# A recommendation tower's interaction in products of four samples, with its chain spread over quarter steps and a scaling on the Pool

## The chip, the cores and the metric

The kernel runs on one core of one Trainium2 chip. The metric is the device time of one execution, in microseconds. The kernel before took 757.4 us, the median of three runs (755.79 to 758.29).

## The reference

A batch of 2048 samples has 26 sparse features each (rows of 64 numbers from 26 tables) and 256 dense numbers. Cut to what matters:

```python
e = stack([tbl_f[ids[:, f]] for f in range(26)], axis=1)      # 2048 x 26 x 64
x = layer_norm(dense_t @ Wd.T, gd, bd)                        # 2048 x 128
y = layer_norm(einsum('bnd,ed->bne', e, Ws), gs, bs)          # 2048 x 26 x 128
y = layer_norm(einsum('bne,pn->bep', y, Wsi), gsi, bsi)       # 2048 x 128 x 32
T = concatenate([x[:, None, :], swapaxes(y, 1, 2)], axis=1)   # 33 vectors of 128 per sample
Z = einsum('bnd,bmd->bnm', T, T)                              # the interaction
z = layer_norm(Z[:, TRIL_I, TRIL_J] @ Wl.T, gl, bl) * mask    # 528 -> 512, 384 in use
h = maximum(concatenate([z, dense_t], 1) @ W_top1 + b_top1, 0)
h = maximum(h @ W_top2 + b_top2, 0)
out = h @ W_top3                                              # 2048 x 1
```

All data are float32. The interaction needs, for every sample, the products of its own 33 vectors with each other, and nothing across samples.

## The kernel before, in words

**Tiling.** The samples are worked in 16 tiles of 128. A tile's 128 x 26 rows lie as 13 chunks of 128 partitions with two halves of 64 numbers each. A tile is cut into four quarter steps (`w` counts them, 64 in all, and 8 more for what trails). A quarter has 4, 3, 3 and 3 chunks and 32 samples.

**Gathers.** The Pool (GpSimd) runs `gather` (L532 to L551). For each chunk it adds the first row of each feature's table to two columns of ids (L545), waits for that addition (L547), and issues two indirect DMAs that fetch 128 rows of 64 numbers each (L549). The rows are double buffered by tile. Tiles 4 to 13 run in a register loop. The other engines are written out over `w`.

**A quarter step**, for quarter `w`. TensorE transposes the rows (L617). ScalarE copies the transposes out of PSUM (L801). TensorE multiplies them with a Gram matrix (L623). VectorE multiplies that with the rows (L382), into the buffer `scaled`, and sums it (L391), which gives each row's variance. ScalarE takes the root (L809), VectorE the reciprocal (L400), and VectorE scales the rows into `scaled` (L407). TensorE mixes the 26 features into 32 (L634, in windows of a few samples, into one PSUM bank, the 32 numbers of a sample next to each other). ScalarE and VectorE split the result into a high part and a rest (L818, L417). TensorE projects both (L643, L644). VectorE adds a bias (L425). In the next quarter step ScalarE squares (L787), VectorE sums over 32 (L435), ScalarE takes the root (L793), VectorE the reciprocal (L442), and VectorE scales into `r_vec` (L450).

**Interaction** (`interact`, L647). `r_vec` holds per sample 35 vectors, next to each other: ones, x, the 32 of y, a zero. Each sample has one product: 32 stationary columns (its y) and 35 moving ones. Four samples take the four groups of 32 array columns, so that their results stand in four groups of 32 partitions. ScalarE copies the 280 results per partition of a quarter to `zs` (L825). Per tile SP writes `zs` to DRAM (L514, one DMA) and reads it back in seven pieces as `zd`, with samples as columns (L520).

**Linear and top layers.** `zd` is the stationary operand of five products per tile (L670), read in steps of five floats. Then come a layer norm on ScalarE and VectorE, a transposition (L677), and three layers (L690, L701, L708) with ScalarE's bias and relu between them. They trail one to two tiles behind.

**Order.** Each engine executes its list in the written order; semaphores are the only ties between engines. TensorE's order in a quarter step is: transpose, parts of the top layers, Gram product, parts of the layers or the linear product, mix of the same quarter, interaction of the quarter before, projection of the same quarter.

Of the kernel before, what the change touches and what calls it, by code (L numbers as in the profile page):

```python
# [58 lines left out]
STAGES = QUARTERS + 2 * BANKS  # L59
ZQUADS = SPB * 2 // QUAD  # L60
Z_MOVES = len(PLACES) * 16
Z_OUT = 1 * 16
# [24 lines left out]
def block_rows(k):  # L87
    return PLACES[k][0], PROJ - PLACES[k][1]

# [8 lines left out]
def tower(nc, io):  # L98
    with ExitStack() as ctx:
# [50 lines left out]
        ids = [sb(f"ids{i}", [P, 2 * CHUNKS], I32) for i in range(2)]  # L150
# [13 lines left out]
        r_vec = sb("r_vec", [P, QUADS, QUAD, ITEMS])  # L164
        zs = sb("zs", [P, BLOCKS, QUADS, STEPS])
# [20 lines left out]
        ids_seen = sem("ids_seen")  # L186
# [58 lines left out]
        def over_tiles(eng, body):  # L245

            body(0, 0, True, True, False, False)  # L250
            body(1, 1, True, True, True, False)
            body(2, 0, True, True, True, True)
            body(3, 1, True, True, True, True)
            with eng.Fori(2, TILES // 2 - 1) as i:
                body(i * 2, 0, True, True, True, True)
                body(i * 2 + 1, 1, True, True, True, True)
            body(TILES - 2, 0, True, True, True, True)
            body(TILES - 1, 1, False, True, True, True)
            body(TILES, 0, False, False, True, True)
            body(TILES + 1, 1, False, False, False, True)  # L260


        @block.vector
        def _(dve):
# [51 lines left out]
            step(v.memset(r_vec[:, :, :, ONE:X], 1.0))  # L316
            step(v.memset(r_vec[:, :, :, PAD:ITEMS], 0.0))
# [58 lines left out]
            def square_form(k):  # L376
                t, q = divmod(k, BANKS)
                dve.wait_ge(gram_done, k + 1)
                if t:
                    dve.wait_ge(mix_done, min(k - 2, BANKS * t))  # L380
                a, b = GROUPS[q][0], GROUPS[q][-1] + 1
                v.tensor_tensor(scaled[:, a:b, :], bank_g[:, 0:(b - a) * P].rearrange("p (c n) -> p c n", n=P),  # L382
                                rows[t % 2][:, a:b, :], ALU.mult).then_inc(quad_done, 1)

            def row_mean_square(k):
# [5 lines left out]
                v.tensor_reduce(row_var[:, 2 * a:2 * b], scaled[:, a:b, :].rearrange("p c (a d) -> p (c a) d", d=D),  # L391
                                AX_X, ALU.add).then_inc(var_done, 1)

            def row_reciprocal(k):
                t, q = divmod(k, BANKS)
                dve.wait_ge(row_std_done, k + 1)
                if t:
                    dve.wait_ge(rows_scaled, k - 3)
# [3 lines left out]
            def scale_rows(k):  # L402
                t, q = divmod(k, BANKS)
                dve.wait_ge(rstd_done, k + 1)
                dve.wait_ge(var_done, k + 1)
                a, b = GROUPS[q][0], GROUPS[q][-1] + 1
                v.tensor_tensor(scaled[:, a:b, :].rearrange("p c (a d) -> p (c a) d", d=D),  # L407
                                rows[t % 2][:, a:b, :].rearrange("p c (a d) -> p (c a) d", d=D),
                                row_r[:, 2 * a:2 * b].rearrange("p (n o) -> p n o", o=1)
                                .broadcast_to([P, 2 * (b - a), D]), ALU.mult).then_inc(rows_scaled, 1)  # L410
# [9 lines left out]
            def keep_y(k, blk):  # L420
                dve.wait_ge(y_done, 2 * k + blk + 1)
                if k >= 2:
# [3 lines left out]
                    y[:, k % 2, blk, :].rearrange("e (s p) -> e s p", p=PROJ),  # L426
                    bank_y[blk][:].rearrange("e (s p) -> e s p", p=PROJ),
                    y_bias[:].rearrange("e (o p) -> e o p", o=1).broadcast_to([P, SPB, PROJ]),
                    ALU.add).then_inc(y_kept, 1)

            def y_mean_square(k):
# [3 lines left out]
                v.tensor_reduce(y_var[:, k % BANKS, :], y_sq[:, k % 2, :, :].rearrange("e a (s p) -> e (a s) p", p=PROJ),  # L435
# [8 lines left out]
            def y_scale(k, blk):  # L444
                q = k % BANKS
                dve.wait_ge(y_r_done, k + 1)
                if k >= BANKS:
                    dve.wait_ge(z_done, k - 3)
                quad = (2 * q + blk) * (SPB // QUAD)
# [570 lines left out]
```

## Time and profile before

| what | value |
|---|---|
| median of three runs | 757.4 us |
| profiled execution | 755.85 us |
| its span in the trace | 754.0 us |
| granted TensorE clock, mean over the span | 0.93 |
| TensorE products busy | 570.0 us, 76% |
| TensorE weight loads busy | 440.9 us, 58% |
| VectorE busy | 501.4 us, 67% |
| ScalarE busy | 333.1 us, 44% |
| Pool busy | 459.0 us, 61% |

The span goes from the first to the last instruction of one profiled execution. Busy time is the time in which at least one instruction of that engine runs; products and weight loads of TensorE overlap each other. Instructions that only issue a DMA or handle a semaphore don't count as busy. The granted clock is a share of TensorE's full speed.

### The profile page before, as it was taken

Reading aid. Unit: us, or ns where it says so; the run is one execution under the profiler, and the core shown is the slowest. Engines: PE = TensorE matmul, PEld = TensorE weight load, DVE = VectorE, ACT = ScalarE, POOL = GpSimd, SP = SyncE. Lnnn points to the kernel's source line nnn. Section 1 sums busy time; section 2 is a strip of 40 time slices with the busy share of each in tenths; the row PEclk is TensorE's granted clock in tenths of the full one; section 3 lists DMA queues with packets and bytes.
Section 4 is the critical chain, followed back from the end, with each engine's and each line's share of the span. In section 5 each row is a group of like instructions: output and inputs, shape, how many; then the busy total and the mean of one; then the engine's idle time right before and its main releaser. Section 6 shows DMA issues by size and latency. Waiting matters only on the chain.

```text
span 754.0 us, 18142 instructions
## 1 busy us (share of the span) xinstructions
PE 570.0 (76%) x6783; PEld 440.9 (58%) x6783; DVE 501.4 (67%) x837; ACT 333.1 (44%) x791; POOL 459.0 (61%) x628
## 2 busy tenths in 40 slices
PE   3576767777878787878777886788778777778866
PEld 3444545656566665756565755667466666656565
DVE  3757677777777777777767675766776676767710
ACT  0325535454445445444544453444443453444422
POOL 5666666666666666666666666666666666666200
PEclk9767879999999999999999998989999999999989
DMA  8310121212121211112121211212121111212010
GB/s 302 118 22 20 21 68 20 71 21 69 20 70 20 68 24 50 37 20 70 21 69 21 69 21 25 63 23 68 20 69 22 51 39 20 71 21 68 11 49 0
DMA packets 27202, 36.43 MB, mean 48 GB/s; under 512 B 8917, under 2 KB 17775, under 8 KB 26607
## 3 DMA queue, kind: packets, MB, share of 16 engines
q0 software_dynamic: 13312, 13.66, 9.4%
q1 hardware_dynamic: 13808, 21.65, 8.4%
q8 instruction: 54, 0.88, 0.5%
q14 instruction: 28, 0.23, 0.1%
HBM read 26.09 MB, written 9.18 MB: 47 GB/s over the span
## 4 chain that ended last, share of the span: by engine, by line
POOL 48%; issue 42%; PE 4%; DMA 1%; POOLq 1%; DVE 1%; ACT 1%; SPq 0%; DVEq 0%; ACTq 0%
POOL rows L549 41%; POOL ids L545 7%; PE bank_d L690 1%; PE bank_z L670 1%; DMA zx<-zs 1%; POOLq L547 1%; PE bank_z L701 1%; POOLq L548 0%; PE bank_a L634 0%; DMA rows<-in_table,ids 0%; DMA row_base<-in_row_base 0%; SPq L520 0%; PE bank_z L623 0%; DMA zd<-zx 0%; DVE y L425 0%
## 5 line engine op out<-in xcount | busy, mean ns | idle before, releaser
L549 POOL DMA_INDIRECT rows<-in_table,ids x416 | 407.1, 979 | 237.6 <-POOL ids L545 165.9
L417 DVE TENSOR_TENSOR mixed<-bank_a,mixed 64x512 fp32r<-64x512 f32 x128 | 88.1, 688 | 91.7 <-ACT mixed L818 88.1
L818 ACT CAST mixed<-bank_a 64x512 fp32r<-64x512 f32 x128 | 74.2, 580 | 132.9 <-PE bank_a L634 131.3
L634 PE MATMUL bank_a<-wsi_b,scaled 128*128 128x192 f32 (+3 forms) x512 | 92.3, 326 | 46.4 <-DVE scaled L407 46.4
L634 PEld LDWEIGHTS bank_a<-wsi_b,scaled 128*128 128x128 f32 x512 | 80.1, 199 | 77.6 <-DVE scaled L407 77.0
L623 PE MATMUL bank_z<-gram,rows_t 128*128 128x128 f32 x416 | 72.2, 320 | 50.2 <-ACT rows_t L801 50.0
L435 DVE TENSOR_REDUCE y_var<-y_sq 128x32 f32<-128x1024 f32 x64 | 78.1, 1220 | 44.5 <-ACT y_sq L787 44.5
L787 ACT ACTIVATE y_sq<-y 128x512 f32<-128x512 f32 x128 | 80.6, 630 | 60.2 <-DVE y L425 53.6
L623 PEld LDWEIGHTS bank_z<-gram,rows_t 128*128 128x128 f32 x416 | 60.4, 220 | 63.8 <-ACT rows_t L801 63.8
L450 DVE TENSOR_TENSOR r_vec<-y,y_r 128x512 f32<-128x512 f32 x128 | 88.0, 688 | 2.2
L670 PE MATMUL bank_z<-wl,zd 128*128 128x512 f32 x160 | 77.6, 616 | 3.1 <-DMA zd<-zx 3.1
L382 DVE TENSOR_TENSOR scaled<-bank_z,rows 128x512 f32<-128x512 f32 (+1 forms) x64 | 37.8, 591 | 44.6 <-PE bank_z L623 41.0
L690 PE MATMUL bank_d<-z_t,w 128*128 128x128 f32 x384 | 62.6, 307 | 2.2 <-ACT z_t L862 2.2
L643 PE MATMUL bank_b<-mixed,proj_hi 128*128 128x512 f32 x64 | 33.0, 515 | 37.2 <-DVE mixed L417 37.2
L809 ACT ACTIVATE row_std<-row_var,eps 128x8 f32<-128x8 f32 (+1 forms) x64 | 19.2, 300 | 92.8 <-DVE row_var L391 91.1
L657 PE MATMUL bank_z<-r_vec 128*32 128x35 f32 x4096 | 58.6, 204 | 0.4
L690 PEld LDWEIGHTS bank_d<-z_t,w 128*128 128x128 f32 x384 | 57.1, 223 | 2.7 <-issue 2.7
L545 POOL TENSOR_TENSOR ids<-ids_all,row_base 128x2 int32<-128x2 int32 x208 | 51.8, 249 | 7.4 <-DMA row_base<-in_row_base 3.2
L657 PEld LDWEIGHTS bank_z<-r_vec 128*32 128x32 f32 x4096 | 47.9, 112 | 11.8 <-issue 4.5
L670 PEld LDWEIGHTS bank_z<-wl,zd 128*128 128x128 f32 x160 | 45.3, 302 | 16.0 <-DMA zd<-zx 3.3
L617 PE MATMUL bank_z<-ident,rows 128*128 128x128 f32 x208 | 36.7, 293 | 20.7 <-DMA rows<-in_table,ids 18.3
L425 DVE TENSOR_TENSOR y<-bank_b,y_bias 128x512 f32<-128x512 f32 x64 | 44.3, 692 | 8.0 <-PE bank_b L644 1.9
(106 smaller groups left out, 743.0 us busy)
## 6 DMA issues: line engine op xcount, KB each, us to landing
zx<-zs SPq DMA_DIRECT2D x16, 560.0 KB, 3.2
rows<-in_table,ids POOLq DMA_INDIRECT x416, 2.5
dense_t<-in_dense_t SPq DMA_DIRECT2D x1, 2048.0 KB, 8.6
wl<-in_wl SPq DMA_DIRECT2D x1, 1280.0 KB, 13.1
w<-in_w SPq DMA_DIRECT2D x1, 1280.0 KB, 16.0
zd<-zx SPq DMA_DIRECT2D x16, 80.0 KB
wsi_b<-in_wsi_b SPq DMA_DIRECT2D x1, 1248.0 KB, 11.3
zd<-zx SPq DMA_DIRECT2D x16, 70.0 KB
```

The source lines that it names most:

```text
L417: v.tensor_tensor(mixed[other, k % 2, blk, :], bank_m[own, :], mixed[own, k % 2, blk, :].bitcast(F32), ALU.subtract).then_inc(mix_lo, 1)
L435: v.tensor_reduce(y_var[:, k % BANKS, :], y_sq[:, k % 2, :, :].rearrange("e a (s p) -> e (a s) p", p=PROJ), AX_X, ALU.add).then_inc(y_var_ ...
L450: ins = v.tensor_tensor(r_vec[:, quad:quad + SPB // QUAD, :, Y0:PAD], y[:, k % 2, blk, :].rearrange("e (g s p) -> e g s p", g=SPB // QUAD, ...
L545: nc.gpsimd.tensor_tensor(ids[par][:, n:n + 2], ids_all[:, bass.ds(t * (2 * CHUNKS) + n, 2)], row_base[:, n:n + 2], ALU.add).then_inc(ids_ ...
L549: nc.gpsimd.indirect_dma_start(rows[par][:, c, D * blk:D * (blk + 1)], None, io["table"], bass.IndirectOffsetOnAxis(ap=ids[par][:, n:n + 1 ...
L623: mm = pe.matmul(bank_g[:, n * P:(n + 1) * P], rows_t[:, c, :], gram[:], start=True, stop=True)
L634: mm = pe.matmul(bank_m[:, o:o + num * PROJ], scaled[:, c, :], wsi_b[:, w0:w0 + num, :], start=(n == 0), stop=(n == len(wins) - 1), skip_g ...
L657: mm = pe.matmul(bank_i[PROJ * s:PROJ * (s + 1), n * ITEMS:(n + 1) * ITEMS], own[:, Y0:PAD], own, start=True, stop=True)
L670: mm = pe.matmul(bank_l, zd[:, :, s], wl[:, s, :], start=(s == 0), stop=(s == STEPS - 1))
L690: mm = pe.matmul(bank_d[:, k * TILE:(k + 1) * TILE], w1[:, c, k * P:(k + 1) * P], z_t[:, c, :] if c < 3 else dense[c - 3], start=(c == 0), ...
L787: nc.scalar.activation(y_sq[:, k % 2, blk, :], y[:, k % 2, blk, :], ACT.Square).then_inc(y_squared, 1)
L818: nc.scalar.copy(mixed[own, k % 2, blk, :], bank_m[own, :]).then_inc(mix_hi, 1)
```

## The change

1. **Interaction.** `r_vec` is laid out as blocks of 16 samples, with the 35 vectors of a block as the outer and the samples as the inner index. One product takes four samples at once: stationary are their 32 y vectors (128 columns), moving are all their 35 (140 columns), both read in steps of four floats. The result holds all 16 pairs of samples; the four own pairs are picked when `zs` is written to DRAM, in four DMAs. A quarter has 8 products, in batches of 3, 3 and 2 through one PSUM bank, with a copy by ScalarE after each batch.
2. **Layout on the way there.** The mix writes its PSUM bank with the sample as the inner index, in steps of 16 floats. VectorE's sum over 32 reads in steps of 16 floats.
3. **Chain over quarter steps.** The mix and the projection of a quarter run two quarter steps after its transposition (`LAG_M`), the bias, squares and sums three (`LAG_Y`), the scaling and the interaction four (`LAG_R`). The linear product of a tile starts 10 quarter steps after its first transposition; the layers follow at fixed distances. The dense part of the first layer is a step of its own.
4. **Pool.** All tiles are written out. The addition for a chunk is issued one chunk ahead of its gathers. The Pool scales the rows, one chunk in front of each two gathers, seven chunks behind; VectorE's scaling goes. The row variance uses a small buffer of its own, `quad`.

The diff, cut to its core (in the parts left out, indices and semaphore counts follow the same changes):

```diff
-STAGES = QUARTERS + 2 * BANKS
+STAGES = QUARTERS + 4 * BANKS
+LAG_M, LAG_Y, LAG_R = 2, 3, 4
+LINEAR, DENSE = 10, 11
+SCALE_LAG = (CHUNKS + 1) // 2
+ZBATCH = [3, 3, 2]
+ZCOLS = QUAD * ITEMS
-Z_OUT = 1 * 16
+Z_OUT = QUAD * 16
+def due(w, first):
+    return (w - first) % BANKS == 0 and 0 <= tile_of(w, first) < TILES
-        r_vec = sb("r_vec", [P, QUADS, QUAD, ITEMS])
-        zs = sb("zs", [P, BLOCKS, QUADS, STEPS])
+        r_vec = sb("r_vec", [P, 2 * BANKS, ITEMS, SPB])
+        zs = sb("zs", [P, QUAD, BLOCKS, QUADS, STEPS])
...
-                v.tensor_reduce(y_var[:, k % BANKS, :], y_sq[:, k % 2, :, :].rearrange("e a (s p) -> e (a s) p", p=PROJ),
+                v.tensor_reduce(y_var[:, k % BANKS, :].rearrange("e (a s) -> e a s", a=2),
+                                y_sq[:, k % 2, :, :].rearrange("e a (p s) -> e a s p", p=PROJ),
...
+                if LAG_R <= w < QUARTERS + LAG_R:
+                    y_reciprocal(w - LAG_R)
+                    y_scale(w - LAG_R, 0)
+                    y_scale(w - LAG_R, 1)
+                if LAG_Y <= w < QUARTERS + LAG_Y:
+                    keep_y(w - LAG_Y, 0)
+                    keep_y(w - LAG_Y, 1)
                 if w < QUARTERS:
                     square_form(w)
                     row_mean_square(w)
+                if due(w, LINEAR + 2):
+                    linear_reciprocal(tile_of(w, LINEAR + 2))
+                if LAG_M <= w < QUARTERS + LAG_M:
+                    keep_low(w - LAG_M, 0)
+                    keep_low(w - LAG_M, 1)
+                if LAG_Y <= w < QUARTERS + LAG_Y:
+                    y_mean_square(w - LAG_Y)
                 if w < QUARTERS:
                     row_reciprocal(w)
-                    scale_rows(w)
...
-                sp.dma_start(zx.rearrange("j p k g i -> (j p) k g i"), zs[:]).then_inc(z_out, 16)
+                for j in range(QUAD):
+                    sp.dma_start(zx[j], zs[j:P:QUAD, j, :, :, :]).then_inc(z_out, 16)
...
+            def add_base(m):
+                n = m % (2 * CHUNKS)
+                nc.gpsimd.tensor_tensor(ids_all[:, m:m + 2], ids_all[:, m:m + 2], row_base[:, n:n + 2], ALU.add)\
+                    .then_inc(ids_ready, 1)
+            def scale_chunk(i):
+                t, c = divmod(i, CHUNKS)
+                q = group_of(c)
+                if c == GROUPS[q][0]:
+                    pool.wait_ge(rstd_done, BANKS * t + q + 1)
+                    if t:
+                        pool.wait_ge(mix_done, min(BANKS * (t - 1) + q + 2, BANKS * t))
+                nc.gpsimd.tensor_tensor(scaled[:, c, :].rearrange("p (a d) -> p a d", d=D),
+                                        rows[t % 2][:, c, :].rearrange("p (a d) -> p a d", d=D),
+                                        row_r[:, 2 * c:2 * c + 2].rearrange("p (n o) -> p n o", o=1)
+                                        .broadcast_to([P, 2, D]), ALU.mult).then_inc(rows_scaled, 1)
+            add_base(0)
+            for i in range(ALL_CHUNKS + SCALE_LAG):
+                if i >= SCALE_LAG:
+                    scale_chunk(i - SCALE_LAG)
+                if i < ALL_CHUNKS:
+                    t, c = divmod(i, CHUNKS)
+                    q = group_of(c)
+                    if i + 1 < ALL_CHUNKS:
+                        add_base(2 * i + 2)
+                    if t >= 2:
+                        if c == GROUPS[q][0]:
+                            pool.wait_ge(gathered[t % 2][q], (t // 2) * (32 * len(GROUPS[q])))
+                        pool.wait_ge(rows_scaled, i - 2 * CHUNKS + 1)
+                    pool.wait_ge(ids_ready, i + 1)
+                    for blk in range(2):
...
-                    o = (s0 - q * SPB) * PROJ
-                    mm = pe.matmul(bank_m[:, o:o + num * PROJ], scaled[:, c, :], wsi_b[:, w0:w0 + num, :],
+                    o = s0 - q * SPB
+                    mm = pe.matmul(bank_m[:].rearrange("e (p s) -> e s p", p=PROJ)[:, o:o + num, :], scaled[:, c, :], wsi_b[:, w0:w0 + num, :],
...
-                for n in range(ZQUADS):
-                    for s in range(QUAD):
-                        own = r_vec[:, ZQUADS * q + n, s, :]
-                        mm = pe.matmul(bank_i[PROJ * s:PROJ * (s + 1), n * ITEMS:(n + 1) * ITEMS],
-                                       own[:, Y0:PAD], own, start=True, stop=True)
+                first = sum(ZBATCH[:batch])
+                for n in range(ZBATCH[batch]):
+                    blk, g = divmod(first + n, SPB // QUAD)
+                    items = r_vec[:, 2 * q + blk, :, :].rearrange("e i s -> e (i s)")
+                    mm = pe.matmul(bank_i[:, n * ZCOLS:(n + 1) * ZCOLS], items[:, Y0 * SPB + g:PAD * SPB:QUAD],
+                                   items[:, g::QUAD], start=True, stop=True)
...
```

TensorE's order in a quarter step becomes: transpose `w`, mix `w-2`, Gram product `w`, first batch of the interaction `w-4`, layers and linear product as due, second batch, projection `w-2`, third batch, dense part of the first layer as due. ScalarE's order: copy of the third batch of the step before, copy of the transposes, high parts and squares in turn, relus, copy of the first batch, root of the rows, scaling of z, copy of the second batch, root of y, sum of x, root and copy of the linear part.

## Rows read from the trace of the kernel before

**Rows 1.** The page: busy time of each engine, and the chain that ended last, by engine.

```profile
PE 570.0 (76%) x6783; PEld 440.9 (58%) x6783; DVE 501.4 (67%) x837; ACT 333.1 (44%) x791; POOL 459.0 (61%) x628
...
POOL 48%; issue 42%; PE 4%; DMA 1%; POOLq 1%; DVE 1%; ACT 1%; SPq 0%; DVEq 0%; ACTq 0%
```

**Rows 2.** Pool timeline: start us, us, engine, line, operation [idle before <-releaser].

```profile
301.86 0.20 POOL L545 TENSOR_TENSOR ids<-ids_all,row_base 128x2 int32<-128x2 int32 x1
302.87 0.96 POOL L549 DMA_INDIRECT rows<-in_table,ids  x1 [0.81 <-POOL ids L545]
304.13 0.95 POOL L549 DMA_INDIRECT rows<-in_table,ids  x1 [0.30 <-issue]
305.10 0.50 POOL L545 TENSOR_TENSOR ids<-ids_all,row_base 128x2 int32<-128x2 int32 x1
```

**Rows 3.** Pool's waits: who waited for whom, us in total, times, longest.

```profile
POOL rows L549 <- POOL ids L545: 165.9, 205, 0.9
```

**Rows 4.** Busy us by engine in two steady tiles and the last 50 us.

```profile
core 0: us, PE busy (x) PEld busy (x) DVE busy (x) ACT busy (x) POOL busy (x), PEclk, DMA share, GB/s
...
371.50:413.70 42.20, 33.57 (x416) 25.94 (x416) 28.80 (x48) 19.18 (x45) 28.09 (x39) 0.96 0.17 42
...
413.70:455.80 42.10, 33.77 (x418) 25.69 (x416) 30.36 (x51) 20.20 (x47) 26.91 (x36) 0.96 0.17 43
...
704.00:754.00 50.00, 35.46 (x299) 27.74 (x299) 12.91 (x22) 14.73 (x40) 0.27 (x1) 0.90 0.06 20
```

**Rows 5.** Chain of waits near 302 us: start us, us, what.

```profile
302.12 0.76 issue
...
303.27 0.86 issue
```

**Rows 6.** VectorE by shape: busy us, mean ns of one, idle before.

```profile
L435 DVE TENSOR_REDUCE y_var<-y_sq 128x32 f32<-128x1024 f32 x64 | 78.1, 1220 | 44.5 <-ACT y_sq L787 44.5
...
L286 DVE TENSOR_TENSOR gs_row<-ws_t,gs_row 128x128 f32<-128x128 f32 x1 | 0.3, 292 | 0.0
```

**Rows 7.** DMA issues: operation, count, size, median us to landing.

```profile
zx<-zs SPq DMA_DIRECT2D x16, 560.0 KB, 3.2
...
rows<-in_table,ids POOLq DMA_INDIRECT x416, 2.5
```

**Rows 8.** Interaction products in one tile (329 to 371.2 us), by shape.

```profile
L657 PE MATMUL bank_z<-r_vec 128*32 128x35 f32 x256 | 4.0, 201 | 0.1
```

**Rows 9.** Single lines' weight loads: duration ns min/median/max, first and last start, shape.

```profile
L708 PEld LDWEIGHTS bank_z<-h,w x64: 78/83/84, 157.3 to 751.5; 128*1 128x1 f32 x64
...
L657 PEld LDWEIGHTS bank_z<-r_vec x4096: 105/109/165, 56.8 to 723.1; 128*32 128x32 f32 x196
...
L591 PEld LDWEIGHTS bank_z<-wl,fold_w x10: 137/138/234, 50.3 to 54.7; 128*65 128x65 f32 x10
...
L701 PEld LDWEIGHTS bank_z<-h,w x256: 186/192/338, 147.2 to 750.2; 128*128 128x128 f32 x128
...
L670 PEld LDWEIGHTS bank_z<-wl,zd x160: 295/298/319, 109.4 to 736.9; 128*128 128x128 f32 x160
```

**Rows 10.** Timeline: sixteen weight loads of the second layer in a row.

```profile
350.85 1.87 PEld L701 LDWEIGHTS bank_z<-h,w 128*128 128x128 f32 x16
```

**Rows 11.** ScalarE by shape: a copy in runs, a copy in steps.

```profile
L825 ACT COPY zs<-bank_z 128x280 f32<-128x280 f32 x64 | 25.0, 390 | 6.3 <-PE bank_z L657 4.7
...
L840 ACT COPY zd<-sum_x 1x128 f32<-1x128 f32 x16 | 6.8, 424 | 0.4
```

**Rows 12.** TensorE timeline: the loop's first transposes.

```profile
33.24 1.12 PE L617 MATMUL bank_z<-ident,rows 128*128 128x128 f32 x4 [2.22 <-DVE x_t L334]
```

**Rows 13.** TensorE by shape: products done once.

```profile
L598 PE MATMUL bank_z<-x_t,ones 128*128 128x512 f32 x8 | 6.8, 944 | 0.0
...
L591 PE MATMUL bank_z<-wl,fold_w 128*65 128x512 f32 x10 | 4.6, 608 | 0.0
...
L607 PE MATMUL bank_z<-cols,w 128*128 128x1 f32 x24 | 2.7, 247 | 0.0
```

More of the change, by code:

```diff
@@ L147, in tower @@
         sum_x = sb("sum_x", [P, B])
-        ids = [sb(f"ids{i}", [P, 2 * CHUNKS], I32) for i in range(2)]
+        quad = sb("quad", [P, 4, 2 * D])
         rows = [sb(f"rows{i}", [P, CHUNKS, 2 * D]) for i in range(2)]
@@ L243, in tower @@
         block = ctx.enter_context(nc.Block())
[L245 to L260, printed above, removed]
         @block.vector
@@ L485, in _ @@
                     top_weights()
-                if q == 3 and 1 <= tile <= TILES:
-                    linear_reciprocal(tile - 1)
-                if new:
-                    keep_low(w, 0)
-                    keep_low(w, 1)
-                    keep_y(w, 0)
-                    keep_y(w, 1)
         @block.sync
@@ L711, in _ @@
             for w in range(STAGES):
[L712 to L715 removed]
+                if w < QUARTERS:
                     turn(w)
[L717 to L723 removed]
+                if LAG_M <= w < QUARTERS + LAG_M:
+                    mix(w - LAG_M)
+                if w < QUARTERS:
                     gram_product(w)
+                if LAG_R <= w < QUARTERS + LAG_R:
+                    interact(w - LAG_R, 0)
                 if w < 4:
@@ L730, in _ @@
                     fold_bl()
-                if top and q == 0:
-                    first_layer(tile - 2, range(0, 2))
-                if top and q == 1:
-                    first_layer(tile - 2, range(2, 4))
-                if 1 <= tile <= TILES and q == 2:
-                    linear(tile - 1, range(0, 2))
-                if 1 <= tile <= TILES and q == 3:
-                    linear(tile - 1, range(2, STEPS))
-                if new:
-                    mix(w)
-                if old:
-                    interact(w - 1)
-                if new:
-                    project(w)
+                if due(w, LINEAR + 2):
+                    turn_z(tile_of(w, LINEAR + 2))
+                if due(w, LINEAR + 3):
+                    first_layer(tile_of(w, LINEAR + 3))
+                if due(w, LINEAR + 5):
+                    second_layer(tile_of(w, LINEAR + 5))
+                if due(w, LINEAR + 6):
+                    third_layer(tile_of(w, LINEAR + 6))
+                if due(w, LINEAR):
+                    linear(tile_of(w, LINEAR), range(0, 3))
+                if due(w, LINEAR + 1):
+                    linear(tile_of(w, LINEAR + 1), range(3, STEPS))
+                if LAG_R <= w < QUARTERS + LAG_R:
+                    interact(w - LAG_R, 1)
+                if LAG_M <= w < QUARTERS + LAG_M:
+                    project(w - LAG_M)
+                if LAG_R <= w < QUARTERS + LAG_R:
+                    interact(w - LAG_R, 2)
+                if due(w, DENSE):
+                    first_dense(tile_of(w, DENSE))
         @block.scalar
```

224 lines of the change are left out of this document (95 added, 129 removed).

## The prediction

> **What bounds the kernel now.** I read the page's busy line and its chain that ended last, then the Pool's waits and its timeline, then the busy time of all engines over single tiles, then single lines of TensorE. The chain is the Pool: 48% of the span in its gathers and additions and 42% in "issue" [rows 1]. One cycle of a chunk (add two row numbers, gather, gather) starts at 301.86 and the next at 305.10, so 3.24 us [rows 2]. In it the Pool stands 0.81 us between the addition and the first gather; this is the largest wait of that engine, 165.9 us over 205 cycles [rows 3]. 13 such cycles are 42.1 us, and a tile takes 42.1 to 42.2 us in the steady part [rows 4]: the gathers set the pace there. But TensorE is busy for 33.6 of those 42.2 us, so it has 8.6 us of slack per tile and no more. VectorE (30.4) and ScalarE (20.2) have more.
>
> **What the change does, part by part.**
>
> *Pool.* The addition for a chunk is made one cycle ahead, so a gather no longer waits for the addition just before it. What fills the 0.81 us is 0.76 us of "issue" that begins when the addition is over; before the second gather 0.86 us of the same kind runs while the first gather still executes [rows 5]. So issue overlaps execution when nothing has to be waited for. A cycle then holds the step from first to second gather (304.13 - 302.87 = 1.26), the second gather (0.95), the addition (0.20) and the new scaling, with three small gaps of 0.03. The scaling (128x128, two inputs) isn't in the trace on this engine. Lower end: the Pool's own addition of two elements, 0.20. Upper end: the addition of 0.50 in rows 2 plus VectorE's 128x128 product, 0.29 [rows 6], 0.79. I take 0.20 + 0.29 = 0.49, the fixed part from this engine and the elements from the nearest shape. Cycle: 1.26 + 0.95 + 0.20 + 0.49 + 0.09 = 2.99 us (2.70 to 3.29), or 38.9 us per tile (35.1 to 42.8). For the elements there is a price in the Trainium skill, GPSIMD Engine Reference, section 3.1: about 2.6 cycles per element for two inputs, from which I estimate 0.28 us and nearly the same cycle; no trace here shows it.
>
> The scaling also adds a wait: it needs VectorE's reciprocal of that group, and behind it on the Pool stand the gathers seven chunks on, for which the transposes two quarter steps later wait. With three cycles (9.0) and a landing of 2.5 us [rows 7] that loop has 11.5 us on the Pool's side in two quarter steps. The quarter steps I come to are 11.4 us long, which leaves 11 us for transposes, squares and root: covered.
>
> *TensorE.* The interaction now makes 8 products per quarter step, with 128 stationary and 140 moving columns, in place of 32 small ones. A product is two instructions: 4096 records over 64 steps are 64 for 32 products. So 256 instructions and 4.0 us per tile go [rows 8], and 64 instructions come. Both operands are read in steps of 4 floats (16 bytes), because the sample is the inner index of the new layout. What such a step costs can be read from weight loads [rows 9]: 1, 32, 65 and 128 contiguous columns take 83, 109, 138 and 192 ns, a straight line of 83 ns and 0.86 ns per column. The linear product loads zd in steps of 5 floats: 298 ns for 128 columns, 215 above the fixed part, 1.7 ns per column. A load in which no two floats lie near each other runs at half rate. Contiguous loads and products overlap fully: 16 of the second layer follow each other every 0.117 us [rows 10]. So per new instruction: 0.128 us if the step is free (0.117 x 140/128); 0.215 if the load alone is halved; 0.24 if the moving side is too (140 x 1.7 ns); 0.45 if the two didn't overlap. I take 0.22, the load's row, since 16 and 20 bytes are both one float to a stretch of 16 bytes. Per tile 64 x 0.22 = 14.1 us. TensorE's tile becomes 33.6 - 4.0 + 14.1 = 43.7 us: more than the Pool's 38.9 and than the 42.1 of now.
>
> The Trainium skill, SBUF — State Buffer, section on Door 1 (the note on cachelines), says that each access to a new 16-byte line pays, but also gives 4 fp32 as the step that is still free. By its first half the row of zd carries over, and the sum stays; by its second half the step of this change is just free, and the time is that of the first rival. The trace has a step of 5 floats only, which agrees with both.
>
> The mix now writes PSUM in steps of 16 floats. No product here does that. Lower end 0; upper end, halved like the load: 78 windows of 32 columns, twice, are 4992 columns per tile, which at 0.86 ns more is 4.3 us. I take 0, because a float32 column already takes two periods of 2.4 GHz (0.86 ns); the 4.3 is a rival.
>
> *Waits of TensorE.* The interaction goes through one bank of 512 columns in three batches, so the second and third wait for ScalarE's copy of the one before. Between them stand linear, layer or projection products, which cover it in three quarter steps of four. In the fourth the transposes of z come between, and they wait for ScalarE's scaling of z, queued behind the first batch's copy: some 2 us per tile (0, if all is early, to 6, most of today's 8.6 of idle time).
>
> *ScalarE and VectorE.* The copy of 280 elements (0.39) [rows 11] becomes 1120 elements in three: 1.6 us by the same rate; 3.7 by the 424 ns that 128 strided writes take. Per tile 20.2 - 1.6 + 6.2 = 24.8 (or 33): below 43.7. VectorE loses the scaling of rows; its reduction of 1.22 us [rows 6] now reads in steps, doubled at worst: 30.4 + 4.9 is still below. SP issues four copies of zs where it issued one (3.2 us to landing) [rows 7]; that is off the path until the last tile, where up to 1 us.
>
> *Sum, for the span.* First transpose of the loop at 33.2 [rows 12]. 16 tiles x 43.7 = 699.2. Products done once inside the loop: 6.8 + 4.6 + 2.7 = 14.1 [rows 13]. Idle TensorE in the end part: 50.0 - 35.5 = 14.5 in the last 50 us [rows 4], kept, since the chain of transfer, linear product and three layers at the end stays; 15 with the extra copies. Waits 16 x 2 = 32. Together 793.5. The profiled execution took 755.85 for a span of 754.0, and the median of the runs is 1.55 above it: 793.5 + 3.4 = 797 us.
>
> **The rivals.**
>
> *Faster: a step of 16 bytes is read at full rate.* Interaction 64 x 0.128 = 8.2, TensorE's tile 37.8, below the Pool's 38.9. Then the Pool's cycle and its loop with the reciprocal set the pace: 33.2 + 16 x 38.9 + 14.1 + 15 + some 16 of waits = 701, + 3.4: 704 us. It decides from the point where an interaction instruction takes less than 0.18 us: (754 - 33.2 - 14.1 - 15 - 32)/16 = 41.2 per tile, less 29.6, over 64. For it: the trace shows no step of exactly 16 bytes. Against: zd's loads.
>
> *Faster by a little: all of TensorE's waits go, and with denser work its clock stays up.* The granted clock was 0.96 in these tiles [rows 4], with short stretches at the lower of its two levels. 43.7 x 0.96 = 42.0 per tile, 33.2 + 671 + 14.1 + 15 + 3.4 = 737. Against: the transposes of z wait by the order of the program.
>
> *Slower: the mix's writes are halved too.* 16 x 4.3 = 69 more: 866 us. The Trainium skill, Advanced Engine Details and Errata, PSUM Cachelines, states it: any access to PSUM that isn't contiguous significantly slows matmuls. No trace here shows it; by that rule the time is this rival's.
>
> *Slower: the change doesn't free the gathers.* If the 0.81 us stays, a cycle is 3.24 + 0.49 + 0.03 = 3.76, and 208 are 782; with the 50 us after the last gather 832, + 3.4: 835. Against: issue before the second gather overlaps execution.
>
> **How the numbers follow.** Likeliest (TensorE bound, strided interaction): 0.5, own range 765 to 830. First rival 0.20, second 0.08, third 0.15, fourth 0.07. The range 700 to 866 takes in half of the first and of the third rival and leaves under 0.2 out. A measurement of this kernel tells about 0.3% from no change. Faster: 0.20 + 0.07 of the others = 0.27; same 0.03; slower 0.70.
>
> **What would show it.** In the profile after: interaction instructions as 64 per tile, with weight loads near 300 ns (192 would be the first rival) and a spacing near 0.22 us; TensorE busy over 85% of the span; the chain of waits on TensorE, not the Pool; Pool cycles with no 0.8 us before the first gather, and a scaling of about 0.5 us, but stalls before scalings, which wait for VectorE's reciprocal; mix products with the spacing of now (a doubled one is the third rival). The prediction is wrong if those loads take 192 ns, if TensorE still stands idle for 8 us of each tile, or if the chain stays on the Pool.

## The result and the profile after

The changed kernel takes 793.7 us (median of nine runs, 790.5 to 796.8) where the kernel before takes 757.1 (ten runs): 1.048 times as long, with an interval of 1.046 to 1.050. The prediction was 797. The profiled execution took 795.4 us, its span is 793.5, and the mean granted clock is 0.94.

The page's busy line and its chain that ended last, by engine:

```profile
PE 720.6 (91%) x3711; PEld 643.7 (81%) x3711; DVE 514.0 (65%) x773; ACT 381.0 (48%) x919; POOL 551.4 (69%) x836
...
PE 72%; POOL 10%; ACT 7%; issue 5%; DMA 2%; DVE 2%; SPq 1%; ACTq 0%; POOLq 0%; DVEq 0%
```

Against [rows 1] the chain has moved from the Pool (90% with its "issue") to TensorE. TensorE has 3072 fewer instructions and is busy for 150.6 us more.

Two steady tiles (columns as in [rows 4]):

```profile
373.88:417.77 43.89, 42.22 (x226) 38.21 (x225) 30.19 (x46) 22.66 (x54) 35.49 (x55) 0.96 0.18 42
417.77:461.69 43.92, 42.25 (x226) 38.41 (x225) 30.51 (x46) 22.67 (x54) 34.88 (x53) 0.96 0.17 41
```

Of 43.9 us TensorE is busy for 42.2; of 42.2 before it was busy for 33.6. The granted clock is 0.96 in both. The busy time comes from the interaction. Its weight loads (durations: min/median/max; first and last start), its products on the page, and then six of each in a row on the two timelines of TensorE:

```profile
L653 PEld LDWEIGHTS bank_z<-r_vec x1024: 307/310/337, 75.2 to 763.5; 128*128 128x128 f32 x171
```

```profile
L653 PE MATMUL bank_z<-r_vec 128*128 128x140 f32 x1024 | 306.3, 445 | 6.1 <-ACT zs L827 4.8
```

```profile
407.21 1.78 PE L653 MATMUL bank_z<-r_vec 128*128 128x140 f32 x6
408.81 0.40 PE L701 MATMUL bank_z<-h,w 128*128 128x128 f32 x2
```

```profile
407.10 1.52 PEld L653 LDWEIGHTS bank_z<-r_vec 128*128 128x128 f32 x6
```

A load of 128 columns takes 310 ns where one of contiguous columns takes 192 [rows 9]. By the loads one instruction comes every 0.24 us (1.52 less the last load's 0.31, over five steps), by the products every 0.27 (408.81 - 407.21, over six). At 0.25, 64 of them are some 16 us per tile, against 4.0 before [rows 8]. (The page's busy time of the line, 306.3 us or 19.1 per tile, also counts the time in which its last products run beside those of the next line.)

One cycle of the Pool, and its waits (us in total, times, longest):

```profile
400.95 0.41 POOL L524 TENSOR_TENSOR scaled<-rows,row_r 128x128 f32<-128x128 f32 x1
401.31 0.20 POOL L514 TENSOR_TENSOR ids_all<-ids_all,row_base 128x2 int32<-128x2 int32 x1
401.66 0.98 POOL L545 DMA_INDIRECT rows<-in_table,ids_all  x1 [0.15 <-issue]
402.95 0.95 POOL L545 DMA_INDIRECT rows<-in_table,ids_all  x1 [0.30 <-issue]
403.91 0.41 POOL L524 TENSOR_TENSOR scaled<-rows,row_r 128x128 f32<-128x128 f32 x1
```

```profile
POOL rows L545 <- issue: 73.5, 273, 0.3
POOL scaled L524 <- DVE row_r L394: 66.3, 19, 15.8
```

The cycle is 403.91 - 400.95 = 2.96 us, against 3.24 [rows 2]: the gap of 0.81 in front of the first gather is 0.15, and the scaling costs 0.41. So the Pool did get faster, and hardly matters in the steady tiles any more: now it waits for VectorE's reciprocals, which hang on TensorE's transposes and Gram products.

Where the 39.5 us of span come from is read from the first transposes of a tile. Of after, tiles 0, 1 and 15, then of before, tiles 1 and 15 (tile 0 is [rows 12]):

```profile
33.20 1.11 PE L611 MATMUL bank_z<-ident,rows 128*128 128x128 f32 x4 [2.23 <-DVE x_t L328]
...
70.64 0.69 PE L611 MATMUL bank_z<-ident,rows 128*128 128x128 f32 x2 [6.39 <-DMA rows<-in_table,ids_all]
...
680.63 0.60 PE L611 MATMUL bank_z<-ident,rows 128*128 128x128 f32 x4
```

```profile
83.01 0.38 PE L617 MATMUL bank_z<-ident,rows 128*128 128x128 f32 x2
...
674.67 0.66 PE L617 MATMUL bank_z<-ident,rows 128*128 128x128 f32 x4 [1.92 <-DMA rows<-in_table,ids]
```

| stretch | before | after | difference |
|---|---|---|---|
| tile 0 | 49.8 | 37.4 | -12.4 |
| tiles 1 to 14 | 591.7 (42.3 each) | 610.0 (43.6 each) | +18.3 |
| from tile 15's transposes to the end | 79.3 | 112.9 | +33.6 |

With the longer chain a tile's own mix and interaction come later: the first tile gets shorter by that, and the end longer.

### The profile page after: what moved, and what is told of

Its sections match the earlier page's. It is cut to its first block, busy times and chain, and to the rows that moved or that the text cites. A ratio compares the mean times of both kernels' runs of the same rounds, so it can differ in the third digit from the quotient of the medians.

```text
span 793.5 us, 11962 instructions
## 1 busy us (share of the span) xinstructions
PE 720.6 (91%) x3711; PEld 643.7 (81%) x3711; DVE 514.0 (65%) x773; ACT 381.0 (48%) x919; POOL 551.4 (69%) x836
## 4 chain that ended last, share of the span: by engine, by line
PE 72%; POOL 10%; ACT 7%; issue 5%; DMA 2%; DVE 2%; SPq 1%; ACTq 0%; POOLq 0%; DVEq 0%
PE bank_z L653 28%; PE bank_z L666 9%; PE bank_a L628 8%; POOL rows L545 8%; PE bank_d L691 5%; PE bank_z L617 4%; PE bank_z L701 4%; PE bank_d L683 3%; PE bank_z L611 3%; PE bank_b L637 2%; POOL scaled L524 2%; ACT y_sq L788 2%; PE bank_b L638 2%; PE bank_c L637 2%; PE bank_c L638 2%
## 5 line engine op out<-in xcount | busy, mean ns | idle before, releaser
L545 POOL DMA_INDIRECT rows<-in_table,ids_all x416 | 414.1, 995 | 95.4 <-issue 73.5
L653 PE MATMUL bank_z<-r_vec 128*128 128x140 f32 x1024 | 306.3, 445 | 6.1 <-ACT zs L827 4.8
L653 PEld LDWEIGHTS bank_z<-r_vec 128*128 128x128 f32 x1024 | 263.8, 316 | 30.0 <-ACT zs L827 11.5
L827 ACT COPY zs<-bank_z 128x420 f32<-128x420 f32 (+1 forms) x192 | 93.2, 486 | 266.3 <-PE bank_z L653 265.6
L524 POOL TENSOR_TENSOR scaled<-rows,row_r 128x128 f32<-128x128 f32 x208 | 93.5, 450 | 69.8 <-DVE row_r L394 66.3
L419 DVE TENSOR_REDUCE y_var<-y_sq 128x32 f32<-128x1024 f32 x64 | 121.2, 1894 | 2.6 <-ACT y_sq L788 0.7
L376 DVE TENSOR_TENSOR quad<-bank_z,rows 128x512 f32<-128x512 f32 (+1 forms) x64 | 37.8, 591 | 74.6 <-PE bank_z L617 74.2
L514 POOL TENSOR_TENSOR ids_all<-ids_all,row_base 128x2 int32<-128x2 int32 x208 | 53.3, 257 | 3.2 <-DMA row_base<-in_row_base 3.1
L802 ACT COPY rows_t<-bank_z 128x512 f32<-128x512 f32 (+1 forms) x64 | 32.4, 506 | 48.0 <-PE bank_z L611 47.9
L611 PEld LDWEIGHTS bank_z<-ident,rows 128*128 128x128 f32 x208 | 29.1, 157 | 24.4 <-DMA rows<-in_table,ids_all 16.7
```

The lines of the kernel that those rows point to most:

```text
L419: v.tensor_reduce(y_var[:, k % BANKS, :].rearrange("e (a s) -> e a s", a=2), y_sq[:, k % 2, :, :].rearrange("e a (p s) -> e a s p", p=PROJ ...
L524: nc.gpsimd.tensor_tensor(scaled[:, c, :].rearrange("p (a d) -> p a d", d=D), rows[t % 2][:, c, :].rearrange("p (a d) -> p a d", d=D), row ...
L545: nc.gpsimd.indirect_dma_start(rows[t % 2][:, c, D * blk:D * (blk + 1)], None, io["table"], bass.IndirectOffsetOnAxis(ap=ids_all[:, m:m + ...
L611: mm = pe.transpose(bank_t[:, n * P:(n + 1) * P], rows[t % 2][:, c, :], ident[:])
L653: mm = pe.matmul(bank_i[:, n * ZCOLS:(n + 1) * ZCOLS], items[:, Y0 * SPB + g:PAD * SPB:QUAD], items[:, g::QUAD], start=True, stop=True)
L827: nc.scalar.copy(zs[:, :, :, first:first + n, :], bank_i[:, 0:n * ZCOLS].rearrange("p (g k i j) -> p j k g i", g=n, k=BLOCKS, j=QUAD))\
```

## The experiments

Ratios are to the kernel before, run again beside them (756.2 to 756.8 us), each with its interval. "Spacing" is the time from one interaction instruction to the next.

### Is it the step of the reads, and on which side?

Three kernels change only the columns that the interaction reads: on both sides, the stationary alone, the moving alone. Shapes and counts stay, but the columns are those of other samples, so these kernels leave out the products that are wanted.

```diff
-    mm = pe.matmul(..., items[:, Y0 * SPB + g:PAD * SPB:QUAD],
-                   items[:, g::QUAD], start=True, stop=True)
+    mm = pe.matmul(..., items[:, 32 + g * P:32 + (g + 1) * P],            # both, and the load alone
+                   items[:, g * ZCOLS:(g + 1) * ZCOLS], start=True, stop=True)   # both, and the moving alone
```

> The changed kernel, but the interaction reads 128 neighbouring stationary and 140 neighbouring moving columns in place of every fourth (so it multiplies other samples' columns; counts and shapes stay). Theory (the step of 16 bytes halves both reads of TensorE): weight loads fall from 310 to about 192 ns, the spacing of interaction instructions from 0.25 to about 0.13 us, TensorE's work per tile by 64 x 0.12 = 7.7 us from 42.2 to some 34.5; then the Pool's cycle of 2.96 us a chunk, 38.5 us a tile, sets the pace in place of 43.9, and the time falls by 14 x 5.4 plus some 10 in the end part, to 705 to 720 us. Rival (a product of 128 x 140 float32 with accumulating copies costs 0.25 us in any layout, or the waits on ScalarE's copies set the pace): spacing stays above 0.2, time 780 to 795.

> Only the stationary columns are read in a run; the moving ones stay every fourth. Theory (both reads are halved, and each alone sets some 0.22 to 0.24 us): weight loads 192 ns, but spacing still 0.23 to 0.25, time 785 to 796. Rival (only the weight load is slowed by the step): spacing 0.13 and a time as with both in runs, 705 to 720.

> Only the moving columns are read in a run; the stationary ones stay every fourth. Theory (both reads are halved): weight loads stay at 310 ns, spacing 0.22 (the load alone), so 64 x 0.03 = 2 us a tile less, 755 to 785. Rival (only the moving read is slowed): spacing 0.13, 705 to 720.

Both: 755.3 us, 1.000 (0.997 to 1.004). The load alone: 781.7, 1.035 (1.030 to 1.040). The moving side alone: 770.0, 1.019 (1.015 to 1.024). Loads and a row of six, for the three in this order (the granted clock is 1.00 in all three rows):

```profile
L653 PEld LDWEIGHTS bank_z<-r_vec x1024: 186/190/338, 74.6 to 723.7; 128*128 128x128 f32 x171
```

```profile
414.95 0.78 PEld L653 LDWEIGHTS bank_z<-r_vec 128*128 128x128 f32 x6
```

```profile
L653 PEld LDWEIGHTS bank_z<-r_vec x1024: 186/208/333, 74.5 to 748.4; 128*128 128x128 f32 x171
```

```profile
422.93 1.30 PEld L653 LDWEIGHTS bank_z<-r_vec 128*128 128x128 f32 x6
```

```profile
L653 PEld LDWEIGHTS bank_z<-r_vec x1024: 307/329/338, 75.1 to 739.2; 128*128 128x128 f32 x171
```

```profile
418.44 1.48 PEld L653 LDWEIGHTS bank_z<-r_vec 128*128 128x128 f32 x6
```

With the load in runs its duration falls to nearly the contiguous one, and yet six still take 1.30 us, a spacing of 0.22: the moving side alone holds the pace down. With the moving side in runs the load alone does (0.23). Only with both does a row of six fall to 0.78, a spacing of 0.12. The products tell the same: from the first of six to the start of the next line's product it is 1.60 us in the changed kernel, 1.47 with the load in runs, 1.41 with the moving side in runs, 0.72 with both. So each side reads at about half rate by itself, and together they cost hardly more than one: a load of 310 ns fits into a spacing of 0.24 because each begins before the one before it has ended. The 770.0 lies in its range; the 781.7 falls 3 us below its own. The expected 705 to 720 for both in runs was missed by 35 us, though the loads did what was expected. The chain of that kernel shows what took over:

```profile
POOL 65%; issue 17%; PE 9%; DMA 3%; DVE 2%; ACT 2%; SPq 1%; POOLq 1%; DVEq 0%; ACTq 0%
```

### From which step on?

Here both sides read every second float, of other columns.

```diff
+    mm = pe.matmul(..., items[:, 64 * g:64 * g + 2 * P:2],
+                   items[:, 64 * g:64 * g + 2 * ZCOLS:2], start=True, stop=True)
```

> The changed kernel with both operands of the interaction read in steps of 2 floats in place of 4 (other samples' columns are multiplied; counts and shapes stay). Theory (what halves the reads is that no two floats read one after the other lie in the same 16 bytes): two floats lie in each, so loads take 192 ns, spacing 0.12 to 0.13, and the time is that of operands in runs, 750 to 760. Rival (any step over one float halves the rate): loads 298 to 310 ns, spacing 0.25, 788 to 797.

753.4 us, 0.997 (0.994 to 0.999).

```profile
L653 PEld LDWEIGHTS bank_z<-r_vec x1024: 192/195/336, 75.4 to 721.6; 128*128 128x128 f32 x171
```

Six of them in a row:

```profile
417.02 0.82 PEld L653 LDWEIGHTS bank_z<-r_vec 128*128 128x128 f32 x6
```

195 ns, against 190 contiguous and 310 in steps of four, and 0.82 us for six: two floats of each 16 bytes are read at nearly full rate, one of them at half. The time is in the expected range. A step of three floats was not run.

### The same interaction, with its samples next to each other

This computes all that the changed kernel does. `r_vec` holds groups of four samples, so that both operands are contiguous; VectorE writes the groups.

```diff
-    r_vec = sb("r_vec", [P, 2 * BANKS, ITEMS, SPB])
+    r_vec = sb("r_vec", [P, 2 * BANKS, SPB // QUAD, ITEMS, QUAD])
...
-    mm = pe.matmul(..., items[:, Y0 * SPB + g:PAD * SPB:QUAD], items[:, g::QUAD], ...)
+    mm = pe.matmul(..., items[:, Y0 * QUAD:PAD * QUAD], items[:, 0:ZCOLS], ...)
```

> The changed kernel with the four samples of a product next to each other in r_vec, so that both operands are runs and each product still takes its own four samples; VectorE writes r_vec in runs of 128. Theory: as with both in runs, 705 to 720 us, faster than the kernel before by 5 to 7%; VectorE's scaling reads in runs of 4 and may take up to 1.2 us in place of 0.75, which its slack covers. Rival (other waits set the pace): 780 to 795.

754.5 us, 0.999 (0.996 to 1.001): not distinguishable from before, and some 35 us above what was expected here too. The loads are back at 190 ns and TensorE is busy for 596 us, 125 less than in the changed kernel, but only 42 of the span went. TensorE's products as a list and its largest wait (us, times, longest):

```profile
L654 PE MATMUL bank_z<-r_vec 128*128 128x140 f32 x1024 | 166.4, 298 | 13.8 <-ACT zs L828 9.7 <-DVE r_vec L434 3.1
```

```profile
PE bank_z L612 <- DMA rows<-in_table,ids_all: 77.6, 45, 5.8
```

TensorE now waits for rows: the Pool is the bound, with the scaling in its list. From 200 to 500 us its instructions are (busy, mean ns, idle before):

```profile
L546 POOL DMA_INDIRECT rows<-in_table,ids_all x189 | 186.9, 989 | 43.3 <-issue 31.4 <-POOL ids_all L515 10.5
L525 POOL TENSOR_TENSOR scaled<-rows,row_r 128x128 f32<-128x128 f32 x95 | 41.5, 437 | 10.2 <-DVE row_r L394 8.5
L515 POOL TENSOR_TENSOR ids_all<-ids_all,row_base 128x2 int32<-128x2 int32 x95 | 22.8, 240 | 0.0
```

95 cycles in 300 us are 3.16 us each, not 2.96: additions 0.24 for 0.20, scaling 0.44 for 0.41, and 0.11 of waiting for reciprocals. (Part of the stretching goes with VectorE's products; see the last section.)

### The old interaction in the new chain

After's chain and Pool, with before's interaction, layouts and single copy.

```diff
-    ZBATCH = [3, 3, 2]
+    ZBATCH = [8]
...
+    for n in range(ZQUADS):
+        for s in range(QUAD):
+            own = r_vec[:, ZQUADS * q + n, s, :]
+            mm = pe.matmul(bank_i[PROJ * s:PROJ * (s + 1), n * ITEMS:(n + 1) * ITEMS],
+                           own[:, Y0:PAD], own, start=True, stop=True)
```

> The changed kernel with the interaction, the layout and the single copy of zs of the kernel before; chain over quarter steps and Pool as changed. In the version with quads in runs the Pool was the bound: 2.96 us a chunk undisturbed, a start that waits 15.8 us for the first reciprocal, and scalings and gathers stretched now and then. Theory (the Pool with its scaling bounds as soon as TensorE's reads are in runs): TensorE has 4 us a tile less still, and the time stays where that version was, 745 to 757. Rival (TensorE and its waits on ScalarE's copies still set the pace there): 700 to 735.

738.8 us, 0.976 (0.971 to 0.980): below the range of the theory and above its rival's. The chain is the Pool's again:

```profile
POOL 61%; issue 17%; PE 11%; DMA 4%; DVE 2%; ACT 2%; POOLq 1%; SPq 1%; DVEq 0%; ACTq 0%
```

Its tiles take 41.3 us, those of the kernel with runs 41.5; what is gained lies in the end part, 90.1 us from tile 15's transposes against 100.6. So with the Pool as the bound, four samples per product or one makes no difference in the steady part. The granted clock of this run was 0.88, against 0.94 with runs; whether that lengthens its time was not tested.

### What the scaling costs on the Pool

Scaling goes back to VectorE, one instruction per quarter, first in the changed kernel, then with the old interaction, then with samples in runs.

```diff
-            for i in range(ALL_CHUNKS + SCALE_LAG):
-                if i >= SCALE_LAG:
-                    scale_chunk(i - SCALE_LAG)
+            for i in range(ALL_CHUNKS):
...
                     row_reciprocal(w)
+                    scale_rows(w)
```

> The changed kernel with the scaling of rows back on VectorE behind the reciprocal; gathers no longer wait for the scaling seven chunks behind. Theory (TensorE is the bound of the changed kernel, the Pool is not): a tile stays at 43.9 us; only the start, where tile 1's first transposes waited 6.4 us for rows, gets shorter: 783 to 793. Rival (the Pool's scaling is what costs): 755 or less.

> Chain over quarter steps and the addition one chunk ahead, with the interaction of the kernel before and the scaling on VectorE. Theory: the Pool's cycle falls to 2 x 1.26 = 2.5 us a chunk, 33 a tile; TensorE's work is about 32 to 33.6 a tile; a tile takes 34 to 36, and the time is 33 + 16 x 35 + 14 + 15 to 40 for the end part: 620 to 670 us. Rival (the chain over quarter steps brings nothing by itself, waits between the engines keep a tile at 40 or more): 720 to 757.

> Products of four samples with operands in runs, and the scaling on VectorE. Theory: the Pool is out of the way at 33 us a tile, TensorE's work of some 35.6 us a tile (596 us busy with operands in runs, less 27 outside the tiles, over 16) and the wait of 2 us before the transposes of z set 37 to 38 a tile: 665 to 700 us. Rival (waits keep a tile at 40 or more): 735 to 757.

777.9 us, 1.027 (1.024 to 1.031); 629.6, 0.832 (0.830 to 0.835); 664.0, 0.876 (0.873 to 0.878). The first falls some 5 us below its range, the other two are in theirs or 1 us from it. Together with the kernels above, in us:

| interaction | scaling on the Pool | scaling on VectorE |
|---|---|---|
| four samples, steps of 16 bytes (the change) | 794 | 778 |
| four samples, in runs | 754 | 664 |
| one sample (before's) | 739 | 630 |

The busy line of the first shows TensorE as before it, full:

```profile
PE 715.0 (92%) x3711; PEld 639.4 (82%) x3711; DVE 543.1 (70%) x837; ACT 380.6 (49%) x919; POOL 462.6 (60%) x628
```

There the scaling's place is worth 16 us: 10.5 of them at the start, where tile 1 begins at 60.15 instead of 70.64, and most of the rest in tiles of 43.1 us for 43.6. With TensorE light it is worth 109. The Pool of the 630 us kernel:

```profile
300.44 0.20 POOL L527 TENSOR_TENSOR ids_all<-ids_all,row_base 128x2 int32<-128x2 int32 x1
300.79 0.96 POOL L556 DMA_INDIRECT rows<-in_table,ids_all  x1 [0.15 <-POOL ids_all L527]
302.06 0.94 POOL L556 DMA_INDIRECT rows<-in_table,ids_all  x1 [0.30 <-issue]
303.02 0.21 POOL L527 TENSOR_TENSOR ids_all<-ids_all,row_base 128x2 int32<-128x2 int32 x1
```

2.58 us per cycle. Between 630 and 664 only the interaction and the layouts around it differ, ScalarE's fourfold copies and VectorE's longer sum (1.90 us for 1.22) among them. TensorE is busy for 514.7 us in the one and 574.4 in the other: the four-sample product computes 16 pairs and uses four, and its 64 instructions at 0.12 us are 7.7 us per tile where 256 small ones took 4.0 [rows 8]. That this alone makes the 34 us isn't shown: the chain of the 630 us kernel is the Pool's (74%), that of the 664 us kernel goes through TensorE (48%), VectorE (20%) and ScalarE (14%).

### The additions ahead, alone

The kernel before, its Pool written out over all chunks, with each addition one chunk ahead.

```diff
+            add_base(0)
+            for i in range(TILES * CHUNKS):
...
+                if i + 1 < TILES * CHUNKS:
+                    add_base(2 * i + 2)
...
```

> The kernel before, its Pool written out with each addition issued one chunk ahead of its gathers, and nothing else. The Pool's cycle then is some 2.6 us a chunk, 33.8 a tile, as in the version with old interaction and scaling on VectorE. Theory (the chain of waits inside a quarter step is the next bound of the kernel before: where its transposes don't wait for rows, they follow each other in 9.9 to 10.5 us): a tile takes 40 to 41 in place of 42.2, 720 to 745 us; the rest of the 17% needs the chain spread over quarter steps. Rival (the wait of the gathers was all of it): 640 to 670 us.

740.4 us, 0.978 (0.976 to 0.980), as expected. The register loop and a second semaphore count per chunk go with this edit; but the 0.81 us stood before 205 of 208 chunks [rows 3], so in the tiles outside that loop too. Its chain and the Pool's largest wait:

```profile
PE 45%; DVE 27%; issue 14%; ACT 10%; DMA 2%; SPq 1%; DVEq 0%; ACTq 0%
```

```profile
POOL rows L549 <- DVE scaled L407: 82.5, 14, 9.1
```

The gathers are free, and what binds next is the dependence inside a quarter step, TensorE to VectorE to ScalarE and back: the Pool waits 82.5 us for buffers. Spreading the chain over quarter steps takes that away: 740 to 630. With it come the small buffer `quad`, another order of TensorE's work, and waits of the Pool per quarter and not per tile; these were not taken apart.

### One addition for all

The 630 us kernel, with all 416 columns of ids added in one instruction ahead of the first gather.

```diff
+            nc.gpsimd.tensor_tensor(ids_all[:]..., ids_all[:]...,
+                row_base[:].rearrange("p (o n) -> p o n", o=1).broadcast_to([P, TILES, 2 * CHUNKS]), ALU.add)
```

> The version with old interaction and scaling on VectorE, all 416 columns of ids made in one addition before the first gather. Its Pool was the bound at 2.6 us a chunk, of which 0.08 to 0.1 is left over for the addition. Theory: cycle 2 x 1.26 = 2.5 us or a little over, 208 x 0.08 to 0.1 = 17 to 21 less, if TensorE (82% busy) allows; 608 to 622 us, less the stretched additions. Rival (TensorE and its waits take over at once): 622 to 632.

614.3 us, 0.812 (0.810 to 0.813), as expected: the fastest version. The addition and then the Pool's steady state:

```profile
L525 POOL TENSOR_TENSOR ids_all<-ids_all,row_base 128x416 int32<-128x416 int32 x1 | 1.0, 982 | 3.1 <-DMA row_base<-in_row_base 3.1
```

```profile
300.09 0.94 POOL L553 DMA_INDIRECT rows<-in_table,ids_all  x1 [0.30 <-issue]
301.33 0.94 POOL L553 DMA_INDIRECT rows<-in_table,ids_all  x1 [0.30 <-issue]
302.58 0.95 POOL L553 DMA_INDIRECT rows<-in_table,ids_all  x1 [0.30 <-issue]
```

208 additions were 48 us of the Pool; one is 0.98. A gather every 1.25 us is what is left, and TensorE is busy for 85% of the span.

## Why the prediction was right, and where two errors met

**The bound.** The step on which all hung was that the strided load runs at half rate, which carried over from zd's row (298 ns) to the interaction (310). TensorE's tile was put at 43.7 us and 2 of waiting; it is 43.9 with 1.7 of waiting for the scaling of z in it:

```profile
423.65 0.55 PE L673 MATMUL bank_z<-ident,z_row 128*128 128x128 f32 x3 [1.67 <-ACT z_row L859]
```

**Within the tile two terms are off.** The interaction was taken at 0.22 us per instruction by the load's row; 0.25 was measured, nearer to the moving side's 0.24, which had been named and not taken: 16 us per tile and not 14.1. The rest of TensorE was kept at 33.6 - 4.0 = 29.6; it is some 42.2 - 16 = 26.2. In part that is where the clock's lower level falls. The granted clock is 0.96 in all tiles shown. In the first tile of [rows 4] the low stretch falls on the second layer (0.51 over its products), whose 16 products take 3.53 us there and 1.97 in the changed kernel's tile:

```profile
392.69 3.53 PE L701 MATMUL bank_z<-h,w 128*128 128x128 f32 x16
```

In the changed kernel's tile it falls in part on a batch of the interaction, which loses nothing by it (see the last section). For the remainder the reading is this: a busy time of before holds stretches in which an instruction is in flight behind a wait, and in a tile without waits they shrink. It was only worked out, not tested by itself.

**Over the span two errors cancel.** The sum agrees to the tenth, 793.5, and that is luck. It had 16 tiles of 45.7, and 33.2 + 14.1 + 15 around them. For tiles 1 to 14 it gives 639.8, and 610.0 was measured: 29.8 too much. For the rest (after the start at 33.2) it gives 2 x 45.7 + 14.1 + 15 = 120.5, and 37.4 + 112.9 = 150.3 was measured: 29.8 too little, though tile 0 alone was put too high (45.7 + 14.1 = 59.8, measured 37.4). The mis-sized term is the end: 45.7 + 15 = 60.7, measured 112.9. It was kept at today's idle time plus the extra copies; but a chain that trails by two to four quarter steps moves a mix, a projection and an interaction behind the last gather. The last copy of `zs` in before and in after, from the chain of waits:

```profile
723.44 0.40 ACT zs L825
```

```profile
764.23 0.40 ACT zs L827
```

From tile 15's first transposes that is 49 us before and 84 after, while what follows it is no longer than it was (30.2 and 28.9): no cost of the extra copies shows. In the kernel with the old interaction and the same lags the whole end is 90.1, so of the 33.6 us some 11 are the lags by themselves and some 23 the four-sample interaction in them: 100.6 with its operands in runs, 112.9 with the steps.

**The Pool.** Additions one cycle ahead do free the gathers, so the fourth rival (835) is out. Cycle 2.99 predicted, 2.96 measured; scaling 0.49 and 0.41. What was called covered, the wait for VectorE's reciprocal, is not covered at the start: the first scaling stands in front of the eighth chunk's gathers and waits until 39.3, since the loop's first transposes come only at 33.2 [rows 12].

```profile
39.30 0.40 POOL L524 TENSOR_TENSOR scaled<-rows,row_r 128x128 f32<-128x128 f32 x1 [15.77 <-DVE row_r L394]
```

**The rivals.** The first (reads at full rate, 704) is false in its premise, and its time was wrong too: with the reads at full rate the kernel takes 754 to 755, not 704. The Pool's tile was 41.5 us where the sum took 38.9, which is 36 us over 14 tiles; the start and the end held some 15 more. So the break-even at 0.18 us per instruction was too kind: even at 0.12 the change only draws level. The second (clock, 737) isn't seen: 0.96 in the steady tiles of both, and the transposes of z still wait. The third (866) is false. The mix's products, of before and of after, on the page of each:

```profile
L634 PE MATMUL bank_a<-wsi_b,scaled 128*128 128x192 f32 (+3 forms) x512 | 92.3, 326 | 46.4 <-DVE scaled L407 46.4
```

```profile
L628 PE MATMUL bank_a<-wsi_b,scaled 128*128 128x192 f32 (+3 forms) x512 | 85.2, 311 | 0.0
```

**ScalarE and VectorE** were put below the bound and are. The sum over 32 grew from 1.22 us [rows 6] to 1.89:

```profile
L419 DVE TENSOR_REDUCE y_var<-y_sq 128x32 f32<-128x1024 f32 x64 | 121.2, 1894 | 2.6 <-ACT y_sq L788 0.7
```

**What the change is made of.** Additions ahead: 757 to 740. Chain over quarter steps, with what comes with it: to 630. Four samples per product with steps of 16 bytes: to 778. Scaling on the Pool: to 794. Two parts together are worth 127 us, and the other two hand back more. The values hold in this order only: scaling on the Pool costs 109 us where TensorE is light and 16 where it is full.

## What to carry to other kernels

Fewer instructions on TensorE are no gain if each reads its operands one float to every 16 bytes, or computes pairs that nobody uses: price a new product by its columns, from the row of a load with the same step. An engine that waits for its own short instruction just before a long one loses the issue time of the long one; put the short one a cycle ahead, or do all of them once at the start. When a chain is spread over more steps, price the end by how many steps now trail behind the last input, with what each of them costs by then.

## What the runs showed of the hardware

At a granted clock of 1.00 both reads of TensorE, stationary and moving, halve their rate at a step of four floats (310 ns for a load of 128 columns, a spacing of 0.22 to 0.24 us by the loads, for 0.12) and not at a step of two (195 ns for the load; six of them in 0.82 us where contiguous ones take 0.78). The Trainium skill, SBUF — State Buffer, section on Door 1, asks for two accesses to a 16-byte line for full rate: the runs agree. The same note of the Trainium skill counts four fp32 as a step that is still free: the runs do not agree, and the measurement decides.

The strided reads don't follow TensorE's clock. Six loads of the changed kernel at the lower level, and the windows row of that stretch (columns as in [rows 4]):

```profile
381.32 1.52 PEld L653 LDWEIGHTS bank_z<-r_vec 128*128 128x128 f32 x6 [0.43 <-issue]
```

```profile
381.32:382.84 1.52, 1.52 (x8) 1.52 (x7) 0.12 (x2) 0.00 (x0) 1.14 (x3) 0.50 0.00 0
```

At a granted clock of 1.00 six take 1.52 us as well (the row at 407.10). With both operands in steps of two, six take 1.44 us at 0.50 (from 412.05) and 0.82 at 1.00: at the lower level the step of four costs next to nothing.

Writes of a product to PSUM in steps of 16 floats cost nothing that shows here: 311 ns after, 326 before, for the same 512 products of the mix, with a median of 326 in both. The Trainium skill, Advanced Engine Details and Errata, PSUM Cachelines, would have any such access slow matmuls down significantly; for these float32 products the runs don't show it.

On the Pool a scaling of 128x128 that takes 0.41 us took 0.94 when VectorE's product with two inputs in SBUF began shortly before it. From the timeline of the changed kernel:

```profile
415.33 1.50 DVE L434 TENSOR_TENSOR r_vec<-y,y_r 128x512 f32<-128x512 f32 x2
...
416.14 0.94 POOL L524 TENSOR_TENSOR scaled<-rows,row_r 128x128 f32<-128x128 f32 x1
```

The scaling ends some 0.25 us after VectorE's second product does. The whole trace bears this out: 25 of the 208 scalings took 0.58 to 0.95 us, and each of them began with or behind the start of such a product and ended 0.25 us after that product's end. The other 183 took 0.40 to 0.47, 118 of them beside other VectorE instructions. It goes the other way too: of the 29 such products that began while a scaling ran, 24 took over 0.72 us, and none of the 128 does in the kernel before or in the one with one addition for all, where the Pool scales nothing. So the two hold each other up, whichever comes second; what it is inside the chip that they wait for, no run here shows.
